# A GNN, attention and tree-FFN layer: ring places moved, level 1's first node at a fixed column, one constants product ahead of the tree

### Which function is being tuned?

```python
for _ in range(DEPTH + 1):                      # 8 levels, 255 nodes
    all_nodes.append(current)
    score = jnp.einsum('td,td->t', flat_x, w1s[current]) + b1s[current]
    all_logits.append(score)
    choice = ((jnp.sign(score) + 1.0) / 2.0).astype(jnp.int32)
    current = current * 2 + choice + 1
path_weights = jax.nn.gelu(jnp.abs(logits), approximate=False)
for i in range(DEPTH + 1):
    nodes_i = all_nodes[i]
    t_i = jnp.einsum('td,tdo->to', flat_x, w2s[nodes_i]) + b2s[nodes_i]   # a 256x256 matrix per node
    out = out + t_i * path_weights[:, i][:, None]
x = x + out
```

### Which lines change?

`EARLY` becomes 29: the scratch region `reg_q` starts at column 29864 in place of 25768, is 14,176 columns long in place of 18,264, and its parts are packed anew. Pairs 29 to 33 are now started where pairs 25 to 29 were; pair 34 waits for the sort and the token numbers, and pair 37 for the transposed weights `gwT`. Before, pair 30 waited for `gwT`. Level 1 has one fixed node (node 1) and ten units in place of two and nine; its units use windows 0 to 9 with constant offsets. The last two of the ten products of constants are taken out, and one product of 128 tokens stands ahead of the tree, with a copy on ScalarE and an addition on GpSimd there; two plus two filler matmuls ahead of the tree are taken out. The stores of `acc` become three. The first output tile is summed after unit 6 of level 1, not 7, and it waits for unit 1 of that level, not 0.

```diff
-EARLY = 25
+EARLY = 29
-FIXED = {l: [n for n in range(2 ** l) if n < HEAD or n % 2] for l in SORTED}
-MOVED = {l: 2 ** l - len(FIXED[l]) for l in SORTED}
-UNITS = {l: MOVED[l] + NW - 1 for l in SORTED}
+FIXED = {l: [n for n in range(2 ** l) if n < HEAD or n % 2] if l != END else [1] for l in SORTED}
+MOVED = {l: 2 ** l - len(FIXED[l]) if l != END else 0 for l in SORTED}
+UNITS = {l: MOVED[l] + NW - (l != END) for l in SORTED}
-B2_AT = ((6, 36), (3, 8), (2, 4), (2, 5), (2, 6), (2, 7), (2, 8), (4, 12), (7, 68), (5, 20))
+B2_AT = ((6, 36), (3, 8), (2, 4), (2, 5), (2, 6), (2, 7), (2, 8), (4, 12))
-        reg = sb("reg", [128, 25768 + 18264])
+        reg = sb("reg", [128, 29864 + 14176])
-        reg_q = reg[:, 25768:]
+        reg_q = reg[:, 29864:]
...
-        onpath = part(reg_q, 5720, 128, NT, 256)
-        xp = part16(reg_q, 7000, 128, BF16, 3, NT, D)
-        Pm = part16(reg_q, 8920, 128, BF16, NT, R)
+        onpath = part(reg_q, 9000, 128, NT, 256)
+        xp = part16(reg_q, 7080, 128, BF16, 3, NT, D)
+        Pm = part16(reg_q, 5480, 128, BF16, NT, R)
...
-        gwT = part(reg_q, 15192, 128, 2, R)
+        gwT = part(reg_q, 11096, 128, 2, R)
...
@@ SyncE, the ring's loads
                 if p == EARLY + 5:
+                    e.wait_ge(p_sort, 4)
+                    e.wait_ge(p_tok, 1)
+                if p == EARLY + 8:
                     e.wait_ge(colp_ready, 1)
                     e.wait_ge(s_gwT, NT)
-                if p == EARLY + 7:
-                    e.wait_ge(p_sort, 4)
-                    e.wait_ge(p_tok, 1)
...
-            e.wait_ge(added, UP[B2_AT[2 * NT - 3]] + 1)
+            e.wait_ge(added, UP[B2_AT[-1]] + 1)
             e.dma_start(out[0:4 * TP, :].rearrange("(t p) d -> p t d", p=TP), acc[:, 0:NT - 1, :]).then_inc(s_acc, 16)
-            e.wait_ge(added, UP[B2_AT[2 * NT - 2]] + 1)
-            e.dma_start(out[4 * TP:4 * TP + WIN, :], acc[0:WIN, NT - 1, :]).then_inc(s_acc, 16)
-            e.wait_ge(added, UP[B2_AT[2 * NT - 1]] + 1)
-            e.dma_start(out[4 * TP + WIN:4 * TP + 112, :], acc[WIN:112, NT - 1, :]).then_inc(s_acc, 16)
+            e.dma_start(out[4 * TP:4 * TP + 112, :], acc[0:112, NT - 1, :]).then_inc(s_acc, 16)
             e.dma_start(out[4 * TP + 112:N, :], acc[112:LAST, NT - 1, :]).then_inc(s_acc, 16)
...
@@ GpSimd, ahead of its additions of the tree
+            e.wait_ge(s_gwT, NT + 1)
+            c(e.tensor_tensor(acc[:, NT - 1, :], acc[:, NT - 1, :], consts, ALU.add))
@@ ScalarE, after the copies of gwT
+            e.wait_ge(p_gwT, NT + 1)
+            e.copy(consts, ps[:, 7, 0:D]).then_inc(s_gwT, 1)
@@ VectorE
             def tile_out(j):
-                e.wait_ge(used, BASE[END] + 2 * j + 1)
+                e.wait_ge(used, BASE[END] + 2 * j + 2)
...
-                    masked(lhs[:, u % NLHS, :, :], t, within(offs[u % RU] & 1023, (NW - 1) * WIN), nid[:, u:u + 1]
-                           ).then_inc(lhs_full, 1)
+                    masked(lhs[:, u % NLHS, :, :], t,
+                           k * WIN if l == END else within(offs[u % RU] & 1023, (NW - 1) * WIN),
+                           0.0 if (l, k) == (END, 0) else nid[:, u:u + 1]).then_inc(lhs_full, 1)
...
-                    if l == END and k == 7:
+                    if l == END and k == 6:
                         tile_out(0)
@@ TensorE
-            keep_busy(0, 2)
             e.wait_ge(s_sort, 4)
             e.wait_ge(s_gwT, 4)
             e.wait_ge(s_tok, 1)
             for b in range(5):
                 mm(ps[:, b, :], zeros_b[:, 0:128], zeros_b[:, :], True, True)
-            keep_busy(4, 3)
+            e.wait_ge(s_gwT, NT)
+            for h in range(2):
+                ins = mm(ps[:, 7, 0:D], gwT[0:128 - h, h, (NT - 1) * TP:R], b2t[0:128 - h, h, :], h == 0, h == 1)
+            ins.then_inc(p_gwT, 1)
+            keep_busy(4, 1)
...
                     if k == 1 and t < len(ORDER) - 1:
+                        if t == 0:
+                            e.wait_ge(s_gwT, NT + 1)
                         spread(t + 1, 0)
...
-                    at_w = (k + 1) * D if l == END else within(at[u % RU] & 4095, (NW - 1) * D)
+                    at_w = k * D if l == END else within(at[u % RU] & 4095, (NW - 1) * D)
                     at_n = within(at[u % RU] >> 12, RING - 1) * (2 * D)
+                    if (l, k) == (END, 0):
+                        at_n = 2 * PAIR0[END] % RING * 2 * D
```

More of the change, by code:

```diff
@@ L139, in part16 @@
             return flat.rearrange(f"p ({' '.join(names)}) -> p {' '.join(names)}", **dict(zip(names, dims)))
-        reg = sb("reg", [128, 25768 + 18264])
-        xin = part(reg, 25768 + 12824, 128, NT, D)
+        reg = sb("reg", [128, 29864 + 14176])
+        xin = part(reg, 29864 + 12824, 128, NT, D)
         acc = sb("acc", [128, NT, D])
         vecT = sb("vecT", [128, 2, 13])
-        vec_b = part(reg, 25768 + 11800, 128, 4 * D)
+        vec_b = part(reg, 29864 + 11800, 128, 4 * D)
         gamma_b, beta_b, bout_b, gout_b = (vec_b[:, v * D:(v + 1) * D] for v in range(4))
@@ L228, in graph_layer @@
         dhot = part(reg, 11124 + HR * EG * JX, EP, HR * EG * 2, WX)
-        raw = part(reg, 25768 + 5376, EP, ED, EG * 2 * DE)
+        raw = part(reg, 29864 + 5376, EP, ED, EG * 2 * DE)
         wn = part(reg_r, 17040, 128, 2, NL, D)
@@ L289, in graph_layer @@
         starts = part16(reg_q, 5160, 128, BF16, R)
-        sel = part16(reg_q, 17752, 3 * LEVELS, BF16, LEVELS, 128)
-        first = part(reg_q, 16472, 1, U)
-        gwT = part(reg_q, 15192, 128, 2, R)
+        sel = part16(reg_q, 13656, 3 * LEVELS, BF16, LEVELS, 128)
+        first = part(reg_q, 13300, 1, U)
+        gwT = part(reg_q, 11096, 128, 2, R)
         xsT = part(reg_w, 1280, 128, 2, R)
@@ L303, in graph_layer @@
         nrow = reg_w[:, 0:2 * R].bitcast(I32)
-        xs = [part(reg_q, 16472, 128, 2, R), part(consts_sb, 0, 128, 2, R)]
+        xs = [part(reg_q, 12376, 128, 2, R), part(consts_sb, 0, 128, 2, R)]
         lhs = part(reg_w, 4672, 128, NLHS, 2, WIN)
@@ L519, in _ @@
                 pair(p)
-            e.wait_ge(added, UP[B2_AT[2 * NT - 3]] + 1)
+            e.wait_ge(added, UP[B2_AT[-1]] + 1)
             e.dma_start(out[0:4 * TP, :].rearrange("(t p) d -> p t d", p=TP), acc[:, 0:NT - 1, :]).then_inc(s_acc, 16)
-            e.wait_ge(added, UP[B2_AT[2 * NT - 2]] + 1)
-            e.dma_start(out[4 * TP:4 * TP + WIN, :], acc[0:WIN, NT - 1, :]).then_inc(s_acc, 16)
-            e.wait_ge(added, UP[B2_AT[2 * NT - 1]] + 1)
-            e.dma_start(out[4 * TP + WIN:4 * TP + 112, :], acc[WIN:112, NT - 1, :]).then_inc(s_acc, 16)
+            e.dma_start(out[4 * TP:4 * TP + 112, :], acc[0:112, NT - 1, :]).then_inc(s_acc, 16)
             e.dma_start(out[4 * TP + 112:N, :], acc[112:LAST, NT - 1, :]).then_inc(s_acc, 16)
-            e.wait_ge(s_acc, 64)
+            e.wait_ge(s_acc, 48)
             e.wait_ge(s_out, 16 * NT)
@@ L564, in _ @@
             for l in SORTED:
-                ins = e.iota(kk[:, COLS[l]], [[2, UNITS[l]]], base=HEAD, channel_multiplier=0,
+                ins = e.iota(kk[:, COLS[l]], [[2, UNITS[l]]], base=HEAD - 2 * (l == END), channel_multiplier=0,
                              allow_small_or_imprecise_dtypes=True)
@@ L1390, in _ @@
                 c(e.tensor_reduce(out=Ow[:, l:l + 1], in_=Gw[:, ::LEAVES >> l], axis=AX.X, op=ALU.add))
-                s, n = LEAVES >> l, min(HEAD, 2 ** l)
-                c(e.tensor_scalar(tab_v[:, BASE[l]:BASE[l] + n], pre_i[:, 0:n * s:s], 960, 10,
+                s, n, n0 = LEAVES >> l, min(HEAD, len(FIXED[l])), FIXED[l][0]
+                c(e.tensor_scalar(tab_v[:, BASE[l]:BASE[l] + n], pre_i[:, n0 * s:(n0 + n) * s:s], 960, 10,
                                   ALU.bitwise_and, ALU.logical_shift_left))
```

### What did one profiled run look like?

One profiled execution on the slowest core, in us unless ns is written; L12 is line 12 of the kernel. 1 busy time (PEld: TensorE's weight loads), 2 busy tenths in 40 slices (PEclk: granted clock), 3 DMA queues, 4 the chain that ended last, 5 costly groups with the idle time before them and its releaser, 6 DMA issues. The chain is left out here.

```text
span 335.6 us, 9200 instructions
## 1 busy us (share of the span) xinstructions
PE 314.8 (94%) x2685; PEld 224.6 (67%) x2691; DVE 236.7 (71%) x689; ACT 162.3 (48%) x497; POOL 127.8 (38%) x249
## 2 busy tenths in 40 slices
PE   7998999999999999798999999999999999997980
PEld 2577869998878888484556666666666666663640
DVE  4846968974456546778889797889876677675680
ACT  2455756531171453374245655545556666653510
POOL 6400001003130314436006665665655555543565
PEclk9999999999999999899999999999999999999995
DMA  6991513737999400001649999999999999996015
GB/s 172 300 173 38 135 51 93 185 103 258 392 387 386 178 0 1 2 0 52 264 141 391 386 386 387 385 386 387 387 386 385 386 386 384 387 386 236 3 22 61
DMA packets 52611, 79.09 MB, mean 236 GB/s; under 512 B 3463, under 2 KB 20051, under 8 KB 52564
## 3 DMA queue, kind: packets, MB, share of 16 engines
q1 hardware_dynamic: 51154, 77.09, 66.2%
q0 software_dynamic: 720, 0.64, 1.7%
q10 hardware_dynamic: 690, 0.77, 0.8%
HBM read 77.21 MB, written 1.30 MB: 234 GB/s over the span
## 5 line engine op out<-in xcount | busy, mean ns | idle before, releaser
L1518 PE MATMUL ps<-reg,reg_w 128*64 (+1 forms) x688 | 154.9, 383 | 2.3 <-DMA reg<-in_L_ffn_w2s_dram 1.2
L1518 PE MATMUL ps<-reg,reg_m 128*64 128x256 f32 (+1 forms) x602 | 134.4, 380 | 0.0
L1518 PEld LDWEIGHTS ps<-reg,reg_w 128*64 128x64 f32 (+1 forms) x688 | 93.5, 138 | 53.3 <-issue 6.3
L655 POOL TENSOR_TENSOR reg_w<-reg_w 128x128 f32 x150 | 72.2, 482 | 79.5 <-ACT reg_w L922 68.4
L1518 PE MATMUL ps<-reg 125*67 125x22 f32 (+9 forms) x919 | 82.4, 245 | 1.4 <-DVE reg L1365 0.9
L1518 PEld LDWEIGHTS ps<-reg,reg_m 128*64 128x64 f32 (+1 forms) x602 | 81.0, 137 | 0.1
L1518 PEld LDWEIGHTS ps<-reg 125*67 125x67 f32 (+5 forms) x921 | 68.1, 127 | 13.8 <-issue 3.1
L921 ACT COPY reg_w<-ps 64x128 f32<-64x128 f32 x150 | 39.5, 263 | 58.4 <-PE ps L1518 58.4
L1457 DVE SCALAR_TENSOR_TENSOR reg_w<-reg_w,nid,reg 128x128 f32 x124 | 48.4, 393 | 22.1 <-PE ps L1518 18.9
L922 ACT COPY reg_w<-ps 64x128 f32<-64x128 f32 x150 | 39.3, 262 | 3.7
L1457 DVE SCALAR_TENSOR_TENSOR reg_m<-reg_w,reg 128x128 f32 x110 | 38.7, 352 | 0.2 <-issue 0.2
(11 more groups left out here) (276 smaller groups left out, 327.9 us busy)
## 6 DMA issues: line engine op xcount, KB each, us to landing
reg<-in_L_ffn_w2s_dram SPq DMA_DIRECT2D x127, 512.0 KB, 11.5
reg<-in_edge_attr_dram SPq DMA_DIRECT2D x13, 336.0 KB
reg<-in_L_gnn_Wc_dram SPq DMA_DIRECT2D x3, 512.0 KB, 5.8
reg<-in_L_gnn_Wn_dram SPq DMA_DIRECT2D x3, 256.0 KB, 4.8
out_dram<-acc SPq DMA_DIRECT2D x1, 512.0 KB
reg<-in_edge_attr_dram SPq DMA_DIRECT2D x13, 39.0 KB
reg<-in_L_mix_w_qkv_dram ACTq DMA_DIRECT2D x1, 384.0 KB, 4.7
reg<-in_x_dram ACTq DMA_DIRECT2D x2, 128.0 KB, 2.8
```

Source lines behind the costliest of these rows:

```text
L655: e.tensor_tensor(to, to, second[:, (BASE2[l] + k) % NSEC, :], ALU.add).then_inc(added, 1)
L1518: return e.matmul(to, lhsT, rhs, start=start, stop=stop, skip_group_check=True)
```

### How long did it take before?

| what | value |
|---|---|
| median of 3 runs | 336.35 us |
| the profiled execution: its own time, its span | 337.33 us, 335.6 us |
| PE (TensorE) busy | 314.8 us, 94% |
| DVE (VectorE) busy | 236.7 us, 71% |
| ACT (ScalarE) busy | 162.3 us, 48% |
| POOL (GpSimd) busy | 127.8 us, 38% |
| DMA, mean over the span | 79.09 MB, 236 GB/s |

### What did the forecast say?

TensorE was taken to bound the tree, the ring's loads to set the pace only near its end, and GpSimd to limit the kernel's end. Sum: -3.2 + 0.1 - 1.0 = -4.1 us, so 332.2 us, range 330.8 to 335.0.

### What happened to the run time?

The kernel now needs 0.61% less time.

The changed kernel takes 334.73 us (median of 21 runs), the kernel before 336.61 us (21 runs): ratio 0.9939, 95% interval 0.9921 to 0.9957, or 2.05 us less (336.61 x 0.0061; 1.4 to 2.7 us). The prediction had 4.1 us less.

A forecast was written before the change was run, and what follows sets the result against it.

The forecast's parts named there:

- The starvation goes, -3.2 us: Near the tree's end, TensorE's waits for the ring's last loads, some 3.2 us around level 5's copies, would vanish.
- the reason given for its safety: In the load ring: restarting 3 us earlier with 4 more pairs in place (5.4 us) gives 8.4 us lead, above 3.2 us.
- the strongest way to the other side: Loads stall at the ring's release, starving TensorE as before; tenth unit and later preamble cost time: about 337.5 us, no separate chance.
- The product of constants, +0.1 us: Ahead of the tree: the new 0.86 us product partly replaces filler, costing 0 to 0.3 us, entered as +0.1 us.
- The end, -1.0 us: At the kernel's end, where GpSimd is the limit, the first output tile comes about 1.0 us sooner after level 1's start.
- Its first half: In level 1: one last GpSimd addition and no addition of constants just before it bring the first tile about 1.0 us sooner.
- the tenth unit behind it cost nothing: In level 1: the tenth unit (0.86 us) falls behind GpSimd's last addition, beside the indirect DMAs, and costs nothing.

### Why was the prediction half wrong?

The change was forecast to save 4.1 us (336.35 to 332.2 us), as the sum of -3.2 us for TensorE's waits for the last matrices, +0.1 us for the product of constants ahead of the tree, and -1.0 us for the end of the kernel. It saves 2.05 us (ratio 0.9939, 0.9921 to 0.9957), and 334.73 us lies inside the range given, 330.8 to 335.0 us, near its upper edge.

**The main cause of what was measured.** Two effects of near size oppose each other. Loads that start earlier take TensorE's starvation near the end of the tree away: with that part of the change alone (`EARLY` 29, the scratch moved, the loads' waits exchanged) the kernel took 332.54 us, ratio 0.9886, and level 1 began 3.2 us sooner after the token numbers were copied. The rest of the change (level 1's ten units and its one fixed node, the product of constants ahead of the tree, three stores of `acc`) costs time: with it alone the kernel took 339.18 us, ratio 1.0070, against 337.36 us of the kernel before in the same series. The cost is a wait of GpSimd for 8 KB of its own program, just at the first of the five indirect DMAs that end the kernel: 3.23 us pass between the first output tile and this DMA, where 1.05 us passed before. The gap goes with the rest of the change (3.22 us with it alone) and not with the loads (1.06 us with them alone). With 64 extra instructions put far ahead of it in GpSimd's program, in a stage where that engine idles, the gap was 1.05 us again and the changed kernel took 332.65 us (ratio to before 0.9855; 2.0 us less than the changed kernel at the same granted clock, 0.986). With 123 such instructions in the kernel before, its gap grew to 3.20 us and its time to 339.95 us (ratio 1.0074). VectorE's work behind the tile was the same with and without the extra instructions, which rules it out.

**The starvation goes, -3.2 us: right.** The stretch from ScalarE's copy of the token numbers to its first copy of level 1 shrank from 150.20 to 147.24 us, 2.96 us. **But the reason given for its safety was mis-sized.** The loads were said to run 8.4 us ahead, 3 us for the earlier start and 5.4 us for four pairs more in place. They did start 3 us earlier and with four pairs more in place, then filled all 40 places of the ring and stood still from about 177 to 182 us, since a place is free only after its units. This is the mechanism that the prediction named as the strongest way to the other side. It took 5 of the 8.4 us and left 3.4 us at the last pair of level 5, which landed 136.65 us after the token copy in place of 140.06 us. That was just enough: TensorE's wait for this pair was passed 0.03 us after it landed, without an idle stretch behind it. That the starvation went in spite of the missing 5 us was in part luck.

**The product of constants, +0.1 us: right.** From ScalarE's copy of the token numbers to its first copy of the tree it was 5.90 us, before 5.89 us.

**The end, -1.0 us: this step failed; it was +1.1 us.** Its first half held: one addition of GpSimd less in level 1, and the addition of constants ahead of it gone, brought the first output tile 1.07 us sooner after level 1's first copy (2.82 us in place of 3.89 us), and the tenth unit behind it cost nothing (the last tile is summed from 322.03 us on, its indirect DMA starts at 327.97 us). The step that failed was one that the prediction took without saying so, that the first indirect DMA follows its tile by the same 1.05 us as before. In the kernel before GpSimd's program transfer came ahead of the tile (320.81 us, tile at 322.59 us), where GpSimd had to wait anyway, and no row of waits named it. The change moved the number of GpSimd instructions that stand in its program ahead of the first indirect DMA from 585 to 580, and the transfer now came behind the wait for the tile, at 318.35 us, with the tile at 317.12 us. The term was thus mis-sized by 2.1 us, which is all of the missing 2.05 us.

The Trainium skill, page "Runtime: NRT & Kernel Launch", section "Instruction fetch mechanics", says that an engine's sequencer fetches the next part of its program by its own DMA queue while it runs the current one, in blocks of 16 KiB, and that the cost is mostly hidden. The trace of the kernel before agrees on the cost for the transfers inside the tree: beside those at 206.4, 247.4 and 282.8 us GpSimd is never idle for more than 0.52 us, no longer than elsewhere there. The measurements differ in the size, as queue 14 moves 8 KB at a time (22 packets, 0.18 MB), and in the last transfer, which cost 2.2 us in the changed kernel.

Open: the rest of the change alone was 2.4 us slower by its ratio (1.8 us by the medians) and 1.1 us slower by its trace; the difference is not explained. Nor is it shown why this last transfer of GpSimd's program starts only when it is needed, when the earlier ones do not hold the engine up, nor which part of the program it brings.

### What carries over to other kernels?

When a short chain at the end of a kernel runs through an engine with few, late instructions, look for instruction transfers between its last wait and its next instruction; here such a stop was worth 2.2 us, and where it fell depended on the number of instructions ahead of it. Waits that are already met, put where the engine idles, tell such a stop from real work. When a change starts loads into a ring earlier, count the lead only up to the ring's size: what has no free place stands still until its first user is done. And time the parts of a combined change alone: here a gain of 3 to 4 us and a loss of 1 to 2.4 us looked like one small gain.

### What did the runs show of the hardware?

GpSimd's instructions came in transfers of 8 KB, on a queue that brings those of other engines too: the 64 instructions put into GpSimd's program moved four transfers of the changed kernel by some 15 to 18 us (that at 204.75 us to 189.95 us, that at 318.35 us to 302.73 us) and left those at 210.74, 252.28 and 289.38 us where they were but for the 1.9 us by which the whole execution was later. The one near the end stopped GpSimd for about 2.2 us: between its last passed wait (317.24 us) and the start of the indirect DMA (320.35 us) stand 3.11 us, in the kernel before 0.93 us (322.71 to 323.64 us); from the transfer's start to GpSimd's next instruction it was 1.76 us in the changed kernel (318.35 to 320.11 us) and in the kernel before with waits put ahead (324.31 to 326.08 us). In the three kernels with the gap the transfer started 1.07 to 1.11 us after GpSimd's last passed wait, and in the two without it in which it came near the end (before, and with the loads' part alone) 0.13 and 0.09 us after the start of GpSimd's last addition. The place of the stop followed the count of instructions ahead of it: a shift of 64 took it out of the end, a shift of 123 in the other kernel put it in. In the timeline such a stop is put down to another engine ("4.57 <-DVE reg L1472"), which had been done for 3.2 us.
